# A four-layer gated cross-attention and feed-forward kernel: tokens loaded and normalised ahead of the context, and changes in six of its dependency chains

## What was changed

- Front part: the tokens' load is issued in front of the context pairs. VectorE takes their statistics before it takes the context's maximum, and ScalarE's square root moves ahead with them. GpSimd normalises first and rounds img and txt afterwards. VectorE rounds att0 and att1. The maximum of the normalised tokens is taken in two halves, the first before the first d2v product's maximum.
- Layer 2's experts: the router's two shares come from a Tanh placed behind the fourth GELU instead of an Exp ahead of all of them. The ternary sums of layer 3's gate and up weights move here from the place in front of layer 2's attention.
- Paired attention: the first one or two transposes get three multiplications by zeros ahead of them, and VectorE takes the turned weights between two reciprocals.
- Top-32 selection: buffers for all four heads; the sum is made by ScalarE from the exponentials of the 32 values found, in parallel with the last replacement; the multiplications by zeros are spread over the rounds.
- Layer 3's feed-forward: SiLU, product and maximum go by halves of 512 columns, each with its own semaphore step.
- `layer_norm` takes fewer semaphores when nothing is turned.

```diff
@@ Front.sync
         sp.dma_start(c.slots[:, w0:w0 + 512], dram["w0"][:, 0:512]).then_inc(ld["weights_d2v"], 16)
+        sp.dma_start(c.x_all, dram["x"].rearrange("b s d -> s b d")).then_inc(ld["x"], 16)
         for p in range(PAIRS):
             sp.dma_start(c.pairs[:, p, :], dram["ctx_pairs"][p]).then_inc(c.pair_landed[p], 16)
...
-        sp.dma_start(c.x_all, dram["x"].rearrange("b s d -> s b d")).then_inc(ld["x"], 16)
@@ Front.pool
-        pool.wait_ge(self.img_scaled, 1)
-        self.pool_signs(pool, link, "img")
-        pool.wait_ge(self.small_scaled, 1)
-        for n in ("att0", "att1"):
-            self.pool_signs(pool, link, n)
         pool.wait_ge(self.rooted, 1)
         for b in range(G):
             pool.tensor_scalar(c.xn_all[:, b, :], c.x_all[:, b, :], c.ln_mv[:, b, 0:1], c.ln_rstd[:, b:b + 1],
                                ALU.subtract, ALU.mult).then_inc(self.normed, 1)
+        pool.wait_ge(self.img_scaled, 1)
+        self.pool_signs(pool, link, "img")
+        pool.wait_ge(self.small_scaled, 1)
         self.pool_signs(pool, link, "txt")
@@ Front.vector
-        for p in range(PAIRS):
+        dve.wait_ge(c.landed["x"], 16)
+        for b in range(G):
+            last = dve.bn_stats(c.ln_stats[:, b, :], c.x_all[:, b, :])
...
+        look(0)
+        dve.wait_ge(self.std, 1)
+        dve.reciprocal(c.ln_rstd[:, :], c.ln_rstd[:, :]).then_inc(self.rooted, 1)
+        for p in range(1, PAIRS):
             look(p)
...
+        def look_at_tokens(half):
+            dve.wait_ge(self.normed, G // 2 * (half + 1))
+            return dve.tensor_reduce(self.x_top[0:S, half:half + 1], c.xn_all[:, G // 2 * half:G // 2 * (half + 1), :],
+                                     AX.XY, ALU.max, apply_absolute_value=True)
+        link(look_at_tokens(0))
...
+        for n in range(2):
+            self.dve_signs(dve, link, f"att{n}").then_inc(self.rounded_att, 1)
         look_at(9, 1)
...
-        dve.wait_ge(self.normed, G)
-        dve.tensor_reduce(self.x_top[0:S, 0:1], c.xn_all, AX.XY, ALU.max, apply_absolute_value=True)\
+        link(look_at_tokens(1))
+        dve.tensor_tensor(self.x_top[0:S, 0:1], self.x_top[0:S, 0:1], self.x_top[0:S, 1:2], ALU.max)\
            .then_inc(self.x_peaked, 1)
@@ layer2_ffn
+    def sum_gate_and_up(dve):
+
+        dve.wait_ge(c.landed["f3"], 16)
+        for i in range(2):
+            ternary_sums(dve, c, ffn.ternary[i:i + 1], i).then_inc(ffn.summed, 1)
+            yield 2.3
@@ layer2_xattn, round_ffn_weights
-        dve.wait_ge(c.landed["f3"], 16)
-        ternary_sums(dve, c, ffn.ternary[0:2]).then_inc(ffn.summed, 1)
@@ Router
+    def share(self, act, diff_ready, exp_ready):
+
+
+        act.wait_ge(diff_ready, 1)
+        act.activation(self.t, self.t, ACT.Tanh, scale=-0.5).then_inc(exp_ready, 1)
@@ experts, scalar
-            router.scalar(act, diff_ready, exp_ready)
+            if not router.by_tanh:
+                router.scalar(act, diff_ready, exp_ready)
...
+                if u == 3 and router.by_tanh:
+                    router.share(act, diff_ready, exp_ready)
@@ attention_in_pairs, turn
-                pe.wait_ge(attn, 2 * p + 2)
                 if p >= 1:
                     pe.wait_ge(taken, p)
+                if p in early:
+                    fill(c, pe, TURNED, 3)
+                pe.wait_ge(attn, 2 * p + 2)
@@ topk_attention
-                fill(c, pe, 3, (36, 0, 24, 0)[h])
+                if h % 2 == 0:
+                    for signal, value in ((scores, H), (linked_odd, 5 * h // 2 + 2), (linked_odd, 5 * h // 2 + 4),
+                                          (topped, h + 2)):
+                        pe.wait_ge(signal, value)
+                        fill(c, pe, 3, 6)
...
+                for n in range(h, h + 2):
+                    act.wait_ge(topped, n + 1)
+                    act.activation(a.top_exp[:, n, :], a.top[:, n, :, :].rearrange("p r e -> p (r e)"), ACT.Exp,
+                                   bias=a.npeak[:, n:n + 1], accum_out=a.sum[:, n, 0:1]).then_inc(summed, 1)
@@ layer3_ffn, vector
-            dve.wait_ge(gate_act, 1)
-            dve.wait_ge(up_done, 1)
             for n in range(NQ):
-                last = dve.scalar_tensor_tensor(h[:, n * BANK:(n + 1) * BANK], c.psum[0:S, 2 + n, :], su,
-                                                g_act[:, n * BANK:(n + 1) * BANK], ALU.mult, ALU.mult)
+                part = slice(n * BANK, (n + 1) * BANK)
+                dve.wait_ge(gate_act, n + 1)
+                dve.wait_ge(up_done, n + 1)
+                link(dve.scalar_tensor_tensor(h[:, part], c.psum[0:S, 2 + n, :], su, g_act[:, part], ALU.mult,
+                                              ALU.mult))
+                last = dve.tensor_reduce(h_am[:, n:n + 1], h[:, part], AX.X, ALU.max, apply_absolute_value=True)
```

More of the change, by code:

```diff
@@ L320, in layer_norm @@
     src, dst = src[:, 0, :], dst[:, 0, :]
-    with c.stage(name, "chain", "var", "std", "norm", "turned", "act_took", "dve_took") as (
-            block, (linked, var_ready, std_ready, normed, turned, act_took, dve_took)):
+    taking = ("turned", "act_took", "dve_took") if dst_t is not None else ()
+    with c.stage(name, "chain", "var", "std", "norm", *taking) as (block, (linked, var_ready, std_ready, normed, *rest)):
+        turned, act_took, dve_took = rest or (None, None, None)
         @block.vector
@@ L659, in vector @@
         self.dve_signs(dve, link, "d2v").then_inc(self.d2v_ready, 1)
-        for p in range(PAIRS):
+        dve.wait_ge(c.landed["x"], 16)
+        for b in range(G):
+            last = dve.bn_stats(c.ln_stats[:, b, :], c.x_all[:, b, :])
+        last.then_inc(self.stats, 1)
+        dve.wait_ge(self.stats, 1)
+        for b in range(G):
+            last = dve.bn_aggr(c.ln_mv[:, b, :], c.ln_stats[:, b, :])
+        last.then_inc(self.var, 1)
+        look(0)
+        dve.wait_ge(self.std, 1)
+        dve.reciprocal(c.ln_rstd[:, :], c.ln_rstd[:, :]).then_inc(self.rooted, 1)
+        for p in range(1, PAIRS):
             look(p)
@@ L709, in vector @@
         last.then_inc(self.small_scaled, 1)
[L710 to L720, removed]
+        quantise(self.big, self.q, (2, 0), self.inv["vis"])
+        quantise(self.big, self.q, (2, 1), self.inv["vis"])
         look_at(8, 0)
@@ L789, in scalar @@
         preload(c, act, ACT.Sqrt)
+        act.wait_ge(self.var, 1)
+        act.activation(c.ln_rstd[:, :], c.ln_mv[:, :, 1], ACT.Sqrt, bias=c.eps[0:S, :]).then_inc(self.std, 1)
         act.wait_ge(c.landed["weights"], 16)
@@ L963, in tensor @@
         keys(4, 20)
-        pe.wait_ge(self.rounded_w, 4)
+        pe.wait_ge(self.rounded_w, 2)
         pe.wait_ge(self.rows_ready, 3)
@@ L1358, in vector @@
         dve.wait_ge(exp_ready, 1 + self.softmax_first)
-        link(dve.tensor_scalar(m1, t, 1.0, None, ALU.add))
-        link(dve.reciprocal(m2, m1))
-        link(dve.tensor_tensor(m1, m2, t, ALU.mult))
+        if self.by_tanh:
+            dve.tensor_scalar(m2, t, 0.5, 0.5, ALU.mult, ALU.add)
+            link(dve.tensor_scalar(m1, t, -0.5, 0.5, ALU.mult, ALU.add))
+        else:
+            link(dve.tensor_scalar(m1, t, 1.0, None, ALU.add))
+            link(dve.reciprocal(m2, m1))
+            link(dve.tensor_tensor(m1, m2, t, ALU.mult))
         link(dve.tensor_scalar(h1, h1, m2, gate, ALU.mult, ALU.mult))
@@ L1511, in _ @@
         def _(dve):
-            extra = iter(())
+            extra = iter(()) if beside is None else beside(dve)
             if background is not None:
@@ L1787, in _ @@
                                               ALU.min).then_inc(peak, 1)
-                if TO_TURN <= p < N + TO_TURN:
+                if TO_TURN <= p < N + TO_TURN and p - TO_TURN + 1 not in early:
                     take_turned(p - TO_TURN)
@@ L1797, in _ @@
                         dve.reciprocal(a.rsum[:, i:i + 1], total).then_inc(inverted, 1)
+                        if p in early and h == 0:
+                            take_turned(p - 1)
                 if p >= TO_MIX:
@@ L2208, in weigh @@
                     act.wait_ge(turned, h - RING_X + 1)
-                act.activation(a.diag[:, h % RING_X, :], a.masked, ACT.Copy, scale=a.sum[:, h % 2, 1:2])\
+                act.activation(a.diag[:, h % RING_X, :], a.masked, ACT.Copy, scale=a.sum[:, h, 1:2])\
                    .then_inc(weighed, 1)
[L2212 to L2223, removed]
+            for h in range(0, H, 2):
+                for n in range(h, h + 2):
+                    act.wait_ge(peak, n + 1)
+                    act.wait_ge(replaced, n + 1)
+                    act.activation(a.exp[:, n, :], c.psum[0:S, score_banks[n], 0:M], ACT.Exp,
+                                   bias=a.npeak[:, n:n + 1]).then_inc(exp_ready, 1)
+                for n in range(h, h + 2):
+                    act.wait_ge(topped, n + 1)
+                    act.activation(a.top_exp[:, n, :], a.top[:, n, :, :].rearrange("p r e -> p (r e)"), ACT.Exp,
```

(67 more changed lines are left out.)

34 lines of the change are left out of this document (16 added, 18 removed).

## The computation

```
x (8,100,256), ctx_768 (8,361,192), gates tanh(g_xattn[l]), tanh(g_ffn[l])
bitnet_linear(x, W, b):                       # layer 0
    w_scale = max(mean|W|, 1e-5);  qW = sign(W) * (|W| > 0.5*w_scale)
    i_scale = max(max|x|, 1e-8) / 127;  qx = clip(round(x / i_scale), -128, 127)
    return (qx @ qW.T) * (w_scale*i_scale) + b        # max|x| over the whole batch
layer 0: xattn from bitnet_linears (d2v, img, att0, att1 on the context; txt on layernorm(x); f1, f2);
         MoE of 8 experts, top 2, GELU
layer 1: xattn with prompt tokens, 8 heads;    MoE of 8, top 2, SiLU gate
layer 2: xattn, 16 heads, a null key;          MoE of 8, top 2, GELU, inner width 128
layer 3: xattn, 4 heads of 32, the 32 largest scores of 361 kept per row, FiLM and a long convolution;
         FFN: BitLinear (ternary weights by mean|W|, activations by max|h| per row), silu(gate)*up, down
```

## Baseline

| | |
|---|---|
| time, median of 3 runs | 431.83 us (431.33 to 436.12) |
| profiled execution, its own time | 429.88 us |
| its span (slowest core; the cores took 419.7 to 428.1) | 428.1 us |
| TensorE busy | 373.4 us (87%, multiplications by zeros among it) |
| VectorE busy | 299.8 us (70%) |
| ScalarE busy | 208.1 us (49%) |
| GpSimd busy | 92.1 us (22%) |
| mean DMA rate | 131 GB/s |

### Its profile

The page is one execution under the profiler, slowest core; times in us unless marked ns, Lnnn a source line. Parts: engine busy times, 40 slices in busy tenths (PEclk is TensorE's granted clock), DMA queues, the critical chain, the costliest instruction groups (busy, mean ns, idle before and its releaser), DMA issues. The chain is left out here.

```text
span 428.1 us, 6753 instructions; the slowest of 8 cores (419.7 to 428.1 us)
## 1 busy us (share of the span) xinstructions
PE 373.4 (87%) x2255; PEld 255.8 (60%) x2255; DVE 299.8 (70%) x1189; ACT 208.1 (49%) x515; POOL 92.1 (22%) x82
## 2 busy tenths in 40 slices
PE   8787787997887998988979899999779998879885
PEld 3244345885376887854568799954447564454642
DVE  6789676996866799969471598760876556933863
ACT  1466949872459639514690311143398244111532
POOL 1048949999800000000000000020000004500000
PEclk9999999997998999999965999999999999966997
DMA  8996141003299777493000018999500000000000
GB/s 224 259 357 237 59 142 56 2 2 122 109 367 318 225 276 280 149 317 127 0 2 0 2 36 301 331 344 362 197 0 2 0 2 0 2 1 0 0 2 10
DMA packets 6612, 55.88 MB, mean 131 GB/s; under 512 B 1090, under 2 KB 2354, under 8 KB 3250
## 3 DMA queue, kind: packets, MB, share of 16 engines
q1 hardware_dynamic: 6578, 55.46, 38.1%
HBM read 55.35 MB, written 0.10 MB: 130 GB/s over the span
## 5 line engine op out<-in xcount | busy, mean ns | idle before, releaser
L167 PE MATMUL psum<-zeros 128*128 128x512 f16 x249 | 64.8, 404 | 4.2 <-PEq L105 2.9
L1441 PEld LDWEIGHTS psum<-xn_t,slots 128*128 128x128 f32 x544 | 64.1, 192 | 2.5 <-ACT work L1496 1.1
L1441 PE MATMUL psum<-xn_t,slots 128*128 128x100 f32 x544 | 64.3, 275 | 0.6 <-ACT work L1496 0.6
L1460 PE MATMUL psum<-slots,work 128*100 128x256 f32 x208 | 50.7, 389 | 3.4 <-DVE x L1523 1.6
L167 PEld LDWEIGHTS psum<-zeros 128*128 128x128 f16 x249 | 25.0, 103 | 33.7 <-issue 10.3
L2135 DVE SCALAR_TENSOR_TENSOR work<-work 128x128 f32<-128x128 f32 x200 | 43.3, 285 | 0.1
L1460 PEld LDWEIGHTS psum<-slots,work 128*100 128x100 f32 x208 | 33.7, 172 | 13.5 <-issue 3.6
L1941 POOL MEMSET xn_all_t<- 100x1 f32 x1 | 0.1, 98 | 167.4 <-DVE x L1523 167.4
L598 POOL TENSOR_SCALAR q_signs<-slots,t_sums 128x512 f16<-128x512 f32 (+1 forms) x16 | 23.9, 1493 | 33.2 <-DVE t_sums L610 31.5
L599 POOL TENSOR_SCALAR work<-slots,t_sums 128x512 f16<-128x512 f32 (+1 forms) x16 | 26.2, 1636 | 1.5
L313 ACT ACT_TABLE_LOAD x19 | 24.4, 1283 | 1.0 <-PEq L2712 0.7
(11 more groups left out here) (420 smaller groups left out, 757.6 us busy)
## 6 DMA issues: line engine op xcount, KB each, us to landing
slots<-in_f_experts SPq DMA_DIRECT2D x8, 2048.0 KB, 9.4
slots<-in_f_experts SPq DMA_DIRECT2D x8, 1536.0 KB, 7.0
slots<-in_l SPq DMA_DIRECT2D x2, 2048.0 KB, 14.0
slots<-in_f SPq DMA_DIRECT2D x2, 2048.0 KB, 13.6
slots<-in_l SPq DMA_DIRECT2D x1, 4074.0 KB, 24.8
ctx_all_t<-in_l SPq DMA_DIRECT2D x1, 2624.0 KB, 21.0
ctx_all_t<-in_ctx_pairs SPq DMA_DIRECT2D x4, 541.5 KB, 8.1
slots<-in_w SPq DMA_DIRECT2D x1, 2048.0 KB, 21.8
```

The source lines that it names most:

```text
L167: pe.matmul(c.psum[:, bank, 0:cols], c.zeros[:, 0:P], c.zeros[:, 0:cols], start=True, stop=True)
L1441: last = pe.matmul(c.psum[:, bank, j * S:(j + 1) * S], w[:, k, (f0 + j) * P:(f0 + j + 1) * P], c.xn_t[:, k, :], start=(k == 0), stop=(k == ...
L1460: last = pe.matmul(c.psum[0:S, bank, at:at + D], h[:, u % RING_H, j, :], w_down[:, f0 + j, :], start=(f0 + j == 0), stop=(f0 + j == FT - 1))
```

## Measured

Change in run time: -1.6%.

| | before | after |
|---|---|---|
| time, median | 433.98 us (431.33 to 437.37, 4 runs) | 423.48 us (422.31 to 425.23, 4 runs) |
| ratio, 95% interval | | 0.984 (0.9806 to 0.9874) |
| profiled execution: its time; slowest core; all cores | 429.88; 428.1; 419.7 to 428.1 us | 422.31; 420.5; 415.6 to 420.5 us |

The ratio is taken from undisturbed executions alone, which is why it isn't the quotient of the two medians. Applied to the 431.83 us that the forecast started from, it means 6.9 us less, 424.9 us; 425.0 was forecast. In the two profiled executions the slowest core lost 7.6 us and the median core 4.6 (422.25 to 417.65).

The account below looks back on a forecast made before the run. No engine was taken to bound the kernel where the change acts; stages wait in turn on a chain across engines. 1.5 + 3.4 - 1.1 + 1.4 + 0.8 + 0.8 = 6.8 us gave 425.0 us, range 421.5 to 428.5.

Parts of the forecast that it names:

- the paired attention: Layer 1's attention: the multiplications by zeros (fills) put into the paired attention were counted as nothing.
- The front part: Start to the tokens' rounding: loses about 2.9 us first, gains 3.4 and 1 us later, together 1.5 us off.
- the move of the two sums: Layer 2: ternary sums moved from ahead of the attention to the experts, 3.4 us won and 1.1 us lost.
- The selection with the products behind it: Top-32 selection: 1.4 us from sum and reciprocal leaving the tail, 0.8 us from twelve faster products behind it.
- the last feed-forward: Layer 3's feed-forward: products and maximum begin before both SiLU halves are done, for 0.8 us.
- The gains: Front part: 3.4 us from VectorE's wait and the halved tokens' maximum, 1 us from TensorE's shorter wait for att signs.
- The loss: Front part: the tokens, 819 KB put ahead, hold the context up by about 2.9 us.
- the 1.1 us loss: Layer 2's experts: 4.48 us of sums before eight combines, less what the missing Exp saves, cost 1.1 us more.
- In front of the attention: Layer 2: the two sums hold VectorE for 4.48 us; their going brings the attention forward by some 3.4 us.
- The sum and reciprocal: Top-32 selection: they leave the tail, for an estimated 1.4 us.
- the zeros meant to be spread: Top-32 selection: if they hold the clock up and cut the twelve products by a third, another 0.8 us goes.
- The router's Tanh: Layer 2's experts: the saving from the missing Exp, already taken off within the 1.1 us more counted there.

## Afterwards

### Why the sum was right and its steps were not

The time was 0.984 of the kernel before, which is 424.9 us from the 431.83 that the forecast started from; the median of the kernel after was 423.48 us. The forecast was 425.0. That it came so near is luck. By the mean over the cores the changed stages gained 6.0 us together, and of that 3.9 us lie in the paired attention, which was forecast at 0. The front part was forecast at 1.5 us and gave 0, the move of the two sums at 2.3 and lost 0.7 from the norm ahead of layer 2's attention to the first MAX8. The selection with the products behind it gave 2.0 of 2.2, the last feed-forward 0.8 of 0.8. So 4.7 us too much and 3.9 too little nearly cancelled, and the slowest core, which sets the time, gained 7.6 in the profiled executions, 1.6 more than the mean.

**The main cause was a step counted as nothing.** The forecast said that the zeros and the new order in the paired attention are worth 0. They are worth some two thirds of the gain by these ratios. The kernel before with this change alone took 0.990 of its time, 4.3 us less, though the interval (0.9792 to 1.0007) just reaches 1; the changed kernel without it kept only 0.57% of the 1.6% (ratio 0.9943, 0.9905 to 0.9981). In layer 1's attention TensorE used to stand still for 2.06 us, waiting for VectorE's copy of the turned weights, and its granted clock then fell from 1.0 to 0.5, from 2.4 to 1.2 GHz: ten transposes went from 1.17 to 2.08 us. This happened on all eight cores; on one the clock was back after some 3 us and cost nothing that can be seen, the seven others paid 3 to 6 us. With VectorE's copy moved between two reciprocals and three multiplications by zeros ahead of the transposes, the pause is 0.36 us, and seven of eight cores keep the full clock and take 41.1 us instead of 44 to 47.5. A later pause of 1.55 us, for another result of VectorE, is still there, and where the clock fell with the changed attention (7 of 32 cores in four executions) it fell behind that one. Each half of the edit alone brings about as much as the other: 0.65% for the zeros, and for the order some 0.6% (the changed kernel without the zeros stands at 0.9881, without both at 0.9943), each with an uncertainty of 0.3 to 0.5%. The trace of the kernel before could have shown it: the granted clock of its slowest core was 0.83 from 191 to 232 us. This is what the Trainium skill states in "TensorE: Matmul & The Clock Gate", section "What's actually happening": the array's clock is gated by how busy the engine has been lately, and has two levels. The traces agree, 0.5 and 1.0 and nothing lasting between.

**The front part brought 0, not 1.5 us.** The gains were sized well: 4.4 us forecast. The wait for GpSimd and half of the tokens' maximum gave 3.9 us (8.77 to 4.88 us between the last two scales), the img stage 1.0. The loss was mis-sized: 2.9 us by the tokens' bytes, against 4.2 us to the context's scale and 4.8 to the next one. (The tokens are 800 KB in the unit in which a pair is 541.5, so the forecast's own rate gives 2.8.) The last context pair landed 3.2 us later than before, at 16.3 us. VectorE added 0.7, as the tokens land at 10.1 us, their statistics take 3.3 and the four looks follow; the forecast had left this work of VectorE out. And the first half of the tokens' maximum, 1.20 us, now stands in the d2v stage, which grew by 0.6. With the old front put back the tokens' rounding began at 55.86 us, as with the new one at 55.84.

**The move of the two sums was forecast as 2.3 us won and lost 2 to 3 by the stages.** At the experts the 1.1 us loss came as forecast (14.77 to 16.03 us, 1.3). In front of the attention 3.4 us were expected and 1.3 came. Without the sums VectorE waits for the scores, and these come late where TensorE's clock falls: the 32 products ahead of them took 5.42 us on five of eight cores and 3.79 on three. They did so in the kernel before too, but there the sums ended later still, and the first score instruction came 22.8 to 24.1 us after the norm on every core. In the kernel after it came after 19.9 to 21.0 us on the three cores that kept their clock, which is most of the 3.4, and after 21.5 to 22.7 on the others. Why the clock fell there isn't settled. And a term was missing: eight combines behind the sums end late, TensorE waits 2.52 us for the layer norm behind them, its clock falls, and layer 3's projections take 5.86 us instead of 4.46. With the sums put back in front of the attention the projections were at 4.45 us, the experts at 13.94, and the kernel at 421.59 us (0.9808, 0.9767 to 0.9849). That isn't clear of the whole change's 0.984 (0.9806 to 0.9874), but it is clear of the 0.990 that a gain of 2.3 us by the move would have meant.

**The top-32 selection with the products behind it gave 2.0 us of the 2.2 forecast, in the mean over the cores, but not where it was expected.** Between its first and its last MAX8 it gave 0.6 us. Behind the last MAX8 it gave nothing in the median (19.1 us) and 1.4 in the mean (20.1 to 18.8). The sum and reciprocal did leave the tail. But of the zeros meant to be spread, 24 ran in one piece in the second half, and the turning products waited for their end until 374.48 us, with VectorE done at 372.5. The gain lies on the worst cores: that stretch took 17.2 to 22.9 us before and takes 16.9 to 20.2 after. In three traced kernels with the old selection its mean was 19.1 to 20.8 us, in five with the new one 18.4 to 19.0. No run separates the exponentials' sum from the spread zeros.

**The last feed-forward gave the 0.8 us forecast** (12.58 to 11.85 us in the median, 12.63 to 11.85 in the mean): halves let the first product start before the second SiLU. It took 11.84 to 11.86 us on every core of the five traced kernels with the halves, and 12.3 to 13.2 on the others.

The router's Tanh was counted within the experts' 1.1 us and did what it should: with it and the sums elsewhere the experts take 13.94 instead of 14.77 us. The Trainium skill, "ScalarE: Activation LUTs", section "What ACT_TABLE_LOAD costs", gives 1283 ns for a load; the traces have 1.28 us for each. Between two GELUs the Tanh ran without one.

### What to carry to other kernels

Before costing an edit by its waits, read the granted clock window by window: a stage at 0.83 hides more than any wait in it. TensorE's pause of 2.06 us itself cost next to nothing (the core whose clock was back after some 3 us took 41.2 us, against 41.1 with the pause closed), the longer half speed behind it on the other cores up to 6.3 us. Zeros behind the late semaphore only shorten the slow stretch; to close the pause, VectorE's late copy had to come earlier, so that the zeros could start inside it. For the same reason, work put into an idle stretch of VectorE isn't free if TensorE's next input then comes late: price the pause that it makes. The slowest core sets the time, so an event that hits cores by chance counts nearly in full.

### What the runs showed of the hardware that was not expected

- Within one execution the same program keeps its low clock for different times on different cores. With the 2.06 us pause it was low for some 3 us on one core and for 10 to 17 us on seven, and layer 1's attention took 41.2 us on the one and 44.1 to 47.5 on the seven; the longest lost 6.3 us.
- A pause of 1.55 us was followed by a fall on some cores and not on others: on one of eight in the kernel after, on four of eight in the same kernel with the two sums put back.
- Zeros behind the pause of 2.06 us didn't prevent the fall but shortened it: the stage took 42.3 to 42.4 us on five of eight cores and 43.6 to 44.0 on three.
- Two operations of one shape on VectorE differed nearly threefold while GpSimd worked beside it (timeline, kernel after, core 5, VectorE and then GpSimd):

```profile
40.76 0.48 DVE L615 SCALAR_TENSOR_TENSOR work<-slots,t_sums,work 128x256 f16<-128x256 f32 x1
...
41.64 1.33 DVE L615 SCALAR_TENSOR_TENSOR work<-slots,t_sums,work 128x256 f16<-128x256 f32 x1
```

```profile
39.74 1.72 POOL L598 TENSOR_SCALAR work<-slots,t_sums 128x512 f16<-128x512 f32 x1
41.54 1.15 POOL L599 TENSOR_TENSOR work<-q_signs,work 128x512 f16<-128x512 f16 x1
```

The second began 0.10 us after GpSimd's instruction and lasted until 42.97, that instruction until 42.69. The Trainium skill, "SBUF — State Buffer", section "Who interferes with whom", states that a VectorE instruction with two inputs in SBUF contends with a GpSimd instruction that reads SBUF. The second operation agrees. The first doesn't bear it out: it ran beside GpSimd's TENSOR_SCALAR, which reads SBUF too (39.74 to 41.46 us), and took 0.48 us. No experiment separated them.
